# Moving pair products, residuals, gate products and a table load within a round of a delta-rule and mixture kernel

## The edit

TensorE runs the first half of the pair products as six blocks, a `down`, and two blocks, and the second half as four and four, with the next state product and an `up` between. `down(r, 7)` moves ahead of chunk 4's last products. VectorE takes the residual of chunk c + 1 before the late work of slot c, and the odd gate product at the head of the slot. The second addition of the mixture's result moves from slot 5 to the end of slot 4, and the clearing of the state ahead of the last gate product; a new semaphore guards the values that the first residual reads. ScalarE asks for its exp and ln table set at the head of slot 3. The queue stores the pair products one step later in its own order.

```diff
--- before.py
+++ after.py
@@ -339,6 +339,7 @@
         scaled_ready = Signal("scaled_kq_ready", 3)
         kcol_ready = Signal("kcol_ready", 1)
         pt_ready = Signal("pt_ready", 1)
+        vtok_ready = Signal("values_in_columns_ready", 1)
         down_done = Signal("down_done", 2 * BLKS)
         y_evac = Signal("ffn_added", 2, 1)
         s_ready = Signal("state_ready", 1 + NC_SEQ)
@@ -540,7 +541,7 @@
                         if g == 0:
                             for at_ in range(DEPTH):
                                 load_gate(0, at_)
-                    if i == 8 and g < groups:
+                    if i == 9 and g < groups:
                         relayout(g)
                     if i == 11 and p >= 1:
                         store(p - 1)
@@ -773,7 +774,6 @@
                             act.activation(brow[:, 16 * hf:16 * hf + 16, :], chunks(bank(g, "brow", hf)), ACT.Copy) \
                                 .then_inc(emptied(g, "brow", hf), 1)
                 if c == 3 and g is not None:
-                    act.preload_act_table_set("natural_log_exp_and_others")
                     exp_of(g, "decay", decay)
                     norms(g, 0)
                     norms(g, 1)
@@ -899,6 +899,8 @@
                     act.wait_ge(act_a.sem, act_a.at(g, chain[0]))
 
                 for c in range(NC_SEQ):
+                    if g is not None and c == 3:
+                        act.preload_act_table_set("natural_log_exp_and_others")
                     if c and c != 3:
                         gelu(r, 2 * c - 1)
                     if c != 3:
@@ -1178,7 +1180,7 @@
                     dve.wait_ge(act_ready.sem, act_ready.at(g, 3 + v2))
                     dve.transpose(vtok[:, :, v2 * 32:v2 * 32 + 32], chunks(conv[:, 2 + v2, :]))
                 dve.wait_ge(*copied(g, "fromstart", 1))
-                dve.tensor_copy(egend[:], fromst[:, :, C - 1])
+                dve.tensor_copy(egend[:], fromst[:, :, C - 1]).then_inc(vtok_ready.sem, 1)
 
             def product(r, i):
 
@@ -1201,6 +1203,8 @@
                     .then_inc(y_evac.sem, 1)
 
             def chunk_first(p, c, link):
+                if c == 0:
+                    dve.wait_ge(vtok_ready.sem, vtok_ready.at(p, 1))
                 dve.wait_ge(ks_full.sem, ks_full.at(p, c + 1))
                 dve.tensor_tensor(by_two(resid[:]), by_two(bseq(vtok, c)), by_seq(*KS), ALU.subtract).then_inc(r_ready.sem, 1)
                 dve.wait_ge(s_ready.sem, s_ready.at(p, c + 1))
@@ -1280,23 +1284,21 @@
                     ins.then_inc(dve_b.sem, 1)
                     dve.wait_ge(dve_b.sem, dve_b.at(p, chain["b"]))
 
+                if p is not None:
+                    chunk_first(p, 0, link_b)
                 for c in range(NC_SEQ):
-                    if p is not None:
-                        chunk_first(p, c, link_b)
                     if c == 4:
                         product(r, 6)
+                    if c:
+                        product(r, 2 * c - 1)
                     if p and c == 0:
                         statistics2(p - 1)
                     if p is not None and c:
                         out_mean(p, c - 1)
-                    if p is not None and c == 5:
-                        add_ffn(p, 1)
                     if g is not None:
                         early(p, g, after, c, link_a)
                     if p is not None and c == 0:
                         add_ffn(p, 0)
-                    if c:
-                        product(r, 2 * c - 1)
                     if p is not None:
                         if c >= 2:
                             out_turn(p, c - 2, link_b)
@@ -1305,6 +1307,10 @@
                         product(r, 2 * c)
                     if p and c == 5:
                         output(p - 1)
+                    if p is not None and c + 1 < NC_SEQ:
+                        chunk_first(p, c + 1, link_b)
+                    if p is not None and c == 4:
+                        add_ffn(p, 1)
                     if g is not None:
                         late(p, g, c, link_a)
                 if p is not None:
@@ -1319,11 +1325,11 @@
                 product(r, 16)
                 if g is not None:
                     scale(p, g)
+                    dve.memset(state[:], 0.0).then_inc(s_ready.sem, 1)
                 product(r, 17)
                 if g is not None:
                     take_inverse(g, link_a)
                     to_columns(g)
-                    dve.memset(state[:], 0.0).then_inc(s_ready.sem, 1)
                     assert chain["a"] == dve_a.per, chain
                 if p is not None:
                     residual(p)
@@ -1480,7 +1486,7 @@
                             one(g, ("l2", b2, hf), cst[:, col:col + P], half(sq[:, b2, :], hf))
                     turn_gate(g)
                 if c == 4:
-                    pairs(g, 0)
+                    pairs(g, 0, range(0, 6))
                 if c >= 6:
                     project(g, c - 4)
 
@@ -1489,13 +1495,14 @@
                 for hf in range(2):
                     one(g, (name, hf), weights[hf], half(mc, hf))
 
-            def pairs(g, q):
-
-                pe.wait_ge(kq_ready.sem, kq_ready.at(g, 2))
-                for far in (0, 2):
-                    pe.wait_ge(*room(g, "pairs", q + far))
-                hold()
-                for n in range(8):
+            def pairs(g, q, some):
+
+                if 0 in some:
+                    pe.wait_ge(kq_ready.sem, kq_ready.at(g, 2))
+                    for far in (0, 2):
+                        pe.wait_ge(*room(g, "pairs", q + far))
+                    hold()
+                for n in some:
                     for far in (0, 2):
                         cols = slice((8 * (q + far) + n) * C, (8 * (q + far) + n + 1) * C)
                         ins = heads(n, bank_at[("pairs", g, q + far)][0], 2 * C, lambda r: conv[r, 1, cols],
@@ -1639,19 +1646,26 @@
                         chunk_first(p, c)
                     if c != 3:
                         up(r, 2 * c)
+                    if g is not None and c == 5:
+                        pairs(g, 1, range(4, 8))
                     if c != 5:
                         down(r, 2 * c - 2)
                     if p is not None:
                         chunk_middle(p, c)
                     if g is not None:
                         slot(g, c)
+                    if c == 4:
+                        down(r, 7)
+                        if g is not None:
+                            pairs(g, 0, range(6, 8))
                     if c == 5:
                         down(r, 8)
                     if p is not None:
                         chunk_last(p, c)
                     if g is not None and c == 3:
                         sums_of(g, "fromstart", cst[:, C_HEAD:C_HEAD + P], head_far[:])
-                    down(r, 2 * c - 1)
+                    if c != 4:
+                        down(r, 2 * c - 1)
                     if p is not None:
                         outputs_copied(p, c)
                     if p and c == 1:
@@ -1660,11 +1674,11 @@
                         project_w2(p - 1)
                     if p and c == 5:
                         turn_out(p - 1)
-                    if g is not None and c == 4:
-                        pairs(g, 1)
                     if c == 3:
                         up(r, 6)
                     up(r, 2 * c + 1)
+                    if g is not None and c == 4:
+                        pairs(g, 1, range(0, 4))
                 if after is not None:
                     features(after)
                 if g is None:
```

## The program it belongs to

```python
def step(S, inp):                                   # attention, for every token in turn
    q_t, k_t, v_t, g_t, b_t = inp
    S = S * jnp.exp(g_t)[..., None, None]
    kv = jnp.einsum('bhk,bhkv->bhv', k_t, S)
    delta = (v_t - kv) * b_t[..., None]
    S = S + k_t[..., :, None] * delta[..., None, :]
    return S, jnp.einsum('bhk,bhkv->bhv', q_t, S)

# mixture: 2 shared experts, 4 of 16 routed ones a token
shared = einsum('tse,she->th', gelu(einsum('th,seh->tse', xt, shared_up)), shared_down)
act = gelu(einsum('th,reh->tre', xt, routed_up)) * gate[:, :, None]
routed = einsum('tre,rhe->th', act, routed_down)

x = x + attn(xn) + shared + routed                  # xn = layernorm(x)
```

## Where the time went without the edit

| | |
|---|---|
| median of three runs | 1052.66 us (1043.06 to 1055.11) |
| profiled execution, its own time | 1048.12 us |
| its span in the profile | 1046.1 us |
| TensorE matmuls busy | 855.2 us (82%) |
| VectorE busy | 751.9 us (72%) |
| ScalarE busy | 610.3 us (58%) |
| GpSimd busy | 282.3 us (27%) |
| chain that ended last | PE 48%, DVE 26%, ACT 13%, issue 10% |
| mean granted TensorE clock | 0.917 of full |

### One profiled run, no edit

How to read it: one execution, slowest core, us unless ns; L and a number is a source line. 1 busy time by engine, 2 the same in 40 slices (tenths; PEclk the granted TensorE clock), 3 DMA queues, 4 the chain that set the end, 5 groups by cost and what they waited for, 6 DMA issues and landing times.

```text
span 1046.1 us, 43032 instructions
## 1 busy us (share of the span) xinstructions
PE 855.2 (82%) x19112; PEld 577.5 (55%) x19168; DVE 751.9 (72%) x1907; ACT 610.3 (58%) x1071; POOL 282.3 (27%) x380
## 2 busy tenths in 40 slices
PE   2777987889978988889888998789987899788954
PEld 1444555566555755556555665556555665556643
DVE  2758587977679585878769777797859786795351
ACT  5654783667735586556835678266855678233422
POOL 1030024311333114232232223341242223131241
PEclk9579999998988999999989989898999989987986
DMA  3134123302133021431134121330214211430100
GB/s 117 32 95 102 31 64 86 104 23 72 45 93 95 11 83 45 103 83 32 53 82 118 33 73 43 95 97 20 71 55 120 58 36 41 115 93 13 43 23 20
DMA packets 117257, 68.50 MB, mean 65 GB/s; under 512 B 72144, under 2 KB 98128, under 8 KB 117072
## 3 DMA queue, kind: packets, MB, share of 16 engines
q1 hardware_dynamic: 117072, 65.76, 22.9%
HBM read 52.63 MB, written 13.11 MB: 63 GB/s over the span
## 4 chain that ended last, share of the span: by engine, by line
PE 48%; DVE 26%; ACT 13%; issue 10%; DMA 1%; POOL 1%; SPq 0%; DVEq 0%; ACTq 0%; POOLq 0%
PE ps L1385 17%; PE ps L1404 13%; PE ps L1558 9%; DVE conv L972 3%; DVE hid L1192 3%; DVE raw L1262 3%; PE ps L1391 3%; DVE raw L1263 3%; ACT raw L869 2%; PE ps L1614 2%; PE ps L1460 2%; DVE vtok L1179 1%; DVE sdec L1207 1%; PE ps L1452 1%; DVE rl L1061 1%
## 5 line engine op out<-in xcount | busy, mean ns | idle before, releaser
L1558 PE MATMUL ps<-wdown,hid 128*128 128x128 f32 x1152 | 181.6, 306 | 40.8 <-DVE hid L1192 32.5
L1558 PEld LDWEIGHTS ps<-wdown,hid 128*128 128x128 f32 x1152 | 160.7, 211 | 82.6 <-DVE hid L1192 44.6
L1385 PE MATMUL ps<-xnT,wup 128*128 128x512 f32 x288 | 167.7, 673 | 10.7 <-ACT raw L879 6.6
L840 ACT ACTIVATE hid<-ps 128x512 f32<-128x512 f32 x144 | 82.7, 595 | 99.9 <-PE ps L1385 99.2
L591 POOL TENSOR_TENSOR og<-og,ogate 128x128 f32<-128x128 f32 x128 | 81.5, 658 | 177.8 <-DVE og L1223 177.8
L561 POOL TENSOR_TENSOR omr<-oms,small 128x4 f32<-128x4 f32 x64 | 19.4, 303 | 367.8 <-DVE oms L1216 367.8
L972 DVE SCALAR_TENSOR_TENSOR conv<-raw,vecs,conv 128x1024 f32<-128x1024 f32 (+1 forms) x96 | 97.5, 1016 | 10.7 <-ACT conv L687 8.4
L1192 DVE TENSOR_TENSOR hid<-hid,gates 128x512 f32<-128x512 f32 x128 | 91.8, 719 | 9.2 <-ACT hid L840 8.4
L857 ACT ACTIVATE o<-ps 128x256 f32<-128x256 f32 x64 | 25.0, 391 | 106.6 <-PE ps L1404 106.6
L1385 PE MATMUL ps<-hn,wproj 128*128 128x512 f32 x128 | 70.7, 657 | 5.2 <-DVE hn L1107 3.6
L562 POOL TENSOR_TENSOR orr<-omr,small 128x4 f32<-128x4 f32 x64 | 70.1, 1095 | 5.0
(11 more groups left out here) (175 smaller groups left out, 1926.1 us busy)
## 6 DMA issues: line engine op xcount, KB each, us to landing
gates<-scratch_gate_dram SPq DMA_DIRECT2D x256, 128.0 KB, 3.0
xin<-in_x_dram SPq DMA_DIRECT2D x8, 512.0 KB, 4.5
xres<-in_x_dram SPq DMA_DIRECT2D x8, 512.0 KB, 4.6
scratch_a_dram<-raw SPq DMA_DIRECT2D x8, 512.0 KB, 2.6
rl<-scratch_a_dram SPq DMA_DIRECT2D x32, 128.0 KB, 3.7
scratch_t_dram<-raw SPq DMA_DIRECT2D x8, 512.0 KB, 2.8
rl<-scratch_t_dram SPq DMA_DIRECT2D x32, 128.0 KB, 3.7
out_dram<-xres SPq DMA_DIRECT2D x8, 512.0 KB, 3.6
```

Of the source, the lines that this page charges most:

```text
L840: act.activation(hid[:, hid_at(p, n), :], bank(p, "up", n), ACT.Gelu).then_inc(emptied(p, "up", n), 1)
L1385: pe.matmul(bank(g, *job), lhs, rhs, start=True, stop=True).then_inc(filled(g, *job), 1)
L1558: ins = pe.matmul(ps[:, BANK_Y, t * P:(t + 1) * P], h[:, t * P:(t + 1) * P], wdown[:, m, :], start=(m == 0 and t == 0), stop=(m == BLKS - ...
```

## On the chip

Run time went up by 5.1%.

The changed kernel takes 1104.17 us (median of four runs, 1094.63 to 1106.05) against 1049.52 us for the kernel before on the same occasion. The ratio is 1.0508 with a 95% interval of 1.0429 to 1.0587: 5% slower, about 54 us. The ratios leave out executions more than 1.5% above the fastest of their kernel and the medians keep them, so the two can differ a little.

A forecast was written before the change was run, and what follows sets the result against it. No single engine was taken to bound a middle round of about 120 us; +3.6, -3.3, +1.4 and about -1.0 summed to +0.7 us a round, +5 us over seven full rounds, so 1057 us, between 1026 and 1080.

The forecast's parts named there:

- the sum's balance: Over a middle round: +3.6, -3.3, +1.4 and about -1.0 us give +0.7 us, or +5 us over seven full rounds.
- act only from chunk 3 on: From chunk 3 to the inverse TensorE and VectorE take turns, and it is there that the change acts.
- a loss of 3.6 us a round at the sixth gate product: Chunk 3: late work pushed behind TensorE's next state product, so the sixth gate product comes about 3.6 us later.
- of 1.4 us in chunks 5 and 6: Chunks 5 and 6: short waits of VectorE on TensorE's state product add 1.4 us a round.
- gains of 3.3 us (pieces): State products behind the pair products: pairs in pieces remove about 3.3 us a round of TensorE lacking instructions.
- 1.0 us (last gate product and clearing of the state): Last gate product and the state's clearing come sooner: about -1.0 us a round.
- TensorE's waits for gate products are worth little: Over the kernel: most of TensorE's 32.5 us for gate products and 24.8 us for residuals is worth little.
- VectorE being busy: From the pairs to the inverse: VectorE is the busy engine, with the same work in another order; no size given.

## Review

### Why the prediction was wrong

The forecast was 1057 us, no clear change, with 1080 us as the upper bound; 1104 us were measured.

The main cause is the order that the change gives VectorE's queue. It takes the next chunk's residual before the slot's late work, and so waits at TensorE's state product with work behind it that needs nothing of that product: 125.7 us of waiting at the residuals against 18.0 us before. With the residuals put back alone, the changed kernel took 1077.0 us (ratio 1.022 for 1.051). The waiting is not itself the price: with the residual behind the late work in slots 1 and 3 only, VectorE still waited 84.3 us at the residuals, and the kernel took 1072.0 us. It costs where the work behind it is what TensorE needs next.

The second part is the odd gate product at the head of the slot. Where no residual stands in front of it, it waits for ScalarE's GELU with a transpose and a convolution behind it: alone on the old kernel it cost 1.1% (1065.2 us, ratio 1.0041 to 1.0185). With both orders put back and the rest of the change kept, 1057.6 us were measured (ratio 1.0105); this interval overlaps the one with the residuals put back alone, so the second part rests mainly on the run on the old kernel.

The step that failed is the sum's balance. It let the change act only from chunk 3 on, put a loss of 3.6 us a round at the sixth gate product and of 1.4 us in chunks 5 and 6, and let gains of 3.3 us (pieces) and 1.0 us (last gate product and clearing of the state) pay most of it back: 0.7 us a round. A middle round lost 5.8 us: 1.3 us up to the state product of chunk 3 (forecast 0), 3.7 us from there to the `down` behind the sixth gate product (forecast 3.6), 0.2 us from there to the state product of chunk 6 (forecast -1.9), and 0.6 us from there to the next round (forecast -1.0). The main loss was foreseen at its size; no gain paid it back, and a loss in slots 1 and 2 was put at nothing.

Point by point:

- The wait at the sixth gate product was foreseen, about 3.6 us a round. It is there: TensorE waited 4.03 us, against 0.37 us before, since the late work (3.7 us) ran behind the state product.
- Waits of the same kind were granted to chunks 5 and 6 alone, 1.4 us, and nothing was said of slots 0 to 2. What counts in slot 2 is a PSUM bank, a part of the memory that TensorE writes to. VectorE's transpose of the decays frees the bank that TensorE needs next, and it came later behind convolution and gate product. TensorE waited 2.47 us for it in the middle round, and 18.9 us over the kernel (1.6 us before).
- The last gate product and the clearing of the state coming sooner were booked as a gain of 1.0 us. Slot 7's odd gate product does come sooner, and TensorE's wait of 1.95 us for it went. But the first value convolution now runs behind it, ScalarE's copy of the last projection waits 2.90 us for the convolution (0.91 us before), and the next group's transposes wait for the projection's bank, 16.8 us over the kernel (none before). The wait for the clearing, 9.3 us over the kernel, went too; 5.6 us of waiting for VectorE's next additions came in its place.
- The pieces were to remove 3.3 us a round of missing instructions, gaps that TensorE has in its small products. (The gap of 1.92 us stood in the output products, `delta,pt`, not in state products as the forecast had it.) In the middle round that was compared, gaps of 1.92 and 1.42 us became 0.62, 0.21 and 1.31 us: 1.2 us gained, and the rest moved into the next run of small products. Over the kernel such gaps in TensorE's 32x32 products fell from 33.1 to 27.2 us, 0.7 us a round. In the same stretch an `up` came to wait 1.45 us for VectorE's addition of an earlier group's result (0.53 us before).
- That TensorE's waits for gate products are worth little was right in outcome. They fell from 32.5 us to 7.8 us with the gate products ahead alone (10.4 us in the changed kernel with the residuals put back), and the time rose. That VectorE being busy is the reason no run shows.

The Trainium skill, in "Vector Engine (DVE) Microarchitecture Reference", section "1.2 Instruction fetch and dispatch (NX sequencer)", says that the sequencer takes an instruction's semaphore wait before it even reads its opcode. The trace agrees: during VectorE's 4.89 us at the residual of chunk 4 none of the scaling behind it started, though ScalarE had written the first scaling's factor 1.2 us before that wait began.

Left open: with both orders back the kernel is still 1% above the one before (1.0028 to 1.0183). The excess is uneven. The first round with a recurrence took 122.0 us for 115.1 us, the second 122.4 us for 126.4 us. TensorE's mean granted clock in that first round was 0.90, for 0.96 before; with the residual behind the late work in slots 1 and 3, where the same other parts are kept, it was 0.99 and the round took 115.2 us. So the kept parts alone do not settle that round, and which of them costs what was not tried. Nor is the worth of the pieces measured: with the residual back at the head of slot 5, TensorE waited 4.25 us for it in the middle round (0.28 us before), because VectorE's work on the second half of the pairs now stands in front. The pieces alone could not be run on the old order, since TensorE's earlier `down` needs slot 4's gate product ahead.

### What to carry to other kernels

Before an operation moves ahead in an engine's queue, ask what it waits for and what stands behind it: idle time on that engine is no slack if the work behind frees a bank or feeds another engine. A wait that shrinks is no gain by itself; here TensorE's wait for gate products fell from 32.5 to 7.8 us and the kernel slowed by 1.1%. Nor does a sum of waiting tell its cost: 84.3 us and 17.4 us of VectorE's waiting at the residuals went with about the same time (1072.0 and 1077.0 us). Two reorders can also depend on each other: the residual ahead cost 8.1% alone on the old kernel, and the whole change, with the gate products ahead as well, 5.1%. Which other part takes the edge off was not tried.

### What the hardware showed that was not expected

Gaps in which TensorE waits for nothing that the profile shows do not vanish when a run of 128 small matmuls is cut by a `down` of 1.1 us. Over the kernel they fell from 12.2 to 5.4 us in the pair products and rose from 3.0 to 7.0 us in the last of the output products.

The Trainium skill, in "Runtime: NRT & Kernel Launch", section "Instruction fetch mechanics", holds that the fetching of instructions is hidden behind their issue. If these gaps are fetching, the traces differ: 33.1 us in TensorE's 32x32 products before and 27.2 us after. That they are fetching no run here shows.
